# Message passing with one 48-node batch per PSUM bank instead of two 42-node batches

## The chip, the cores and the metric

The kernel runs on one core of one Trainium2 chip. Its time is the device time of one execution in microseconds. The engines are TensorE (PE; PEld is its loading of weights), VectorE (DVE), ScalarE (ACT), GpSimd (POOL) and SyncE (SP). They run side by side and are ordered by semaphores alone.

## What is computed

The reference is one layer on 3125 nodes with 256 channels and 50,000 edges, sorted by their target node. A layer norm of the nodes goes into two branches, a gated graph network and a polynomial attention, whose sum is added to the input; a mixture of experts (8 experts, the best 2 per node) follows. The change lies in the graph network, for each of 3 edge types and 3 steps:

```python
def _gated_graph_conv(x, src, dst, emask, W, wih, whh, bih, bhh):
    h = x
    for i in range(STEPS):
        m = h @ W[i]
        msg = m[src] * emask[:, None]
        agg = jax.ops.segment_sum(msg, dst, num_segments=N)
        h = _gru_cell(agg, h, wih, whh, bih, bhh)
    return h
```

Each node sums the messages of its incoming edges, of each type apart, and a gated recurrent cell (GRU) makes the node's next state from that sum and the old one.

## The kernel before

The attention runs first (to about 590 us), then the three message-passing steps in `gnn` (about 590 to 2460 us), then the experts in `ffn`.

A step of `gnn` has two kinds of work, woven into each other. The first kind is the summing of messages. The edges, in falling order of target, are cut into 195 batches of 256 edges (two rows of 128) for the main pass. POOL gathers the source nodes' rows by indirect DMA (L1534) into a ring of 12 slots (`ring`). DVE makes a one-hot matrix for a batch (`dve_onehot`, L1377): for each edge a 1 in the column of its target, counted from the batch's lowest target, with one window of DT columns for each edge type, so NKEY = 3 x DT columns. PE multiplies rows by one-hots (`count_batch`, L1152): 8 matmuls a batch (2 rows of edges, high and low half of the values, 2 halves of the channels), which add up in PSUM to the sums for one window of nodes. DVE adds that window to the aggregate `agg` in SBUF at an offset read from a register (`dve_add`, L1374). If a batch's targets didn't fit a window, or came after the group of nodes that needs them had begun, a check at the start would send all batches through a preliminary pass (`dve_pre`, `pe_pre`), one by one; otherwise that pass handles one batch a step.

The second kind is the GRU. The 3136 (padded) nodes are cut into 9 groups, from the highest nodes down: 224 nodes, six of 448, then two of 112. A group has 6 units (3 types x 2 channel halves), a unit has 6 pieces of PE work (`pe_unit`, L1229): state to reset gate, aggregate to reset gate, state to candidate, aggregate to candidate, state to update gate, aggregate to update gate. ACT applies the sigmoids and the tanh, DVE five elementwise operations a unit (reset gate, candidate, difference, weigh, new state).

The order is written out in advance. `gate_plan` works out, from assumed times, how many batches are to be done before each piece; the table is PLAN. `pe_batches` puts those batches ahead of the piece on PE, and `dve_batches` puts the same batches' DVE work (a "step" of DVE for each batch) between the unit's elementwise operations. Both engines take their instructions strictly in this order. A group's second piece waits for the adds that its nodes need (`batches_needed`).

What holds PE and DVE together in the kernel before: three PSUM banks hold two batches each (`HALVES`), six windows of 6 x 42 f32 values in all. PE, at an even batch b, waits until batches through b-5 are added; DVE adds two batches at every even step, once PE is done with both, and each add waits for the add before it. One-hots are made three batches ahead, in seven slots:

```python
if b >= SUMS and b % HALVES == 0:
    e.wait_ge(S["added"], s * MB + b - SUMS + HALVES)
```

Of the kernel before, what the change touches and what calls it, by code (L numbers as in the profile page):

```python
# [6 lines left out]
F16 = mybir.dt.float16  # L7
# [3 lines left out]
ALU = mybir.AluOpType  # L11
# [5 lines left out]
P = 128  # L17
# [4 lines left out]
GW = 4 * PT  # L22
GROUPS = NP // GW
LAST = N - PT * (TILES - 1)
DT = 42
NKEY = TYPES * DT
TYPEKEY = 0.25
NODST = 4000
# [10 lines left out]
SIZES = (2 * PT,) + (GW,) * (GROUPS - 1) + (PT, PT)  # L39
GPU = 6  # L40
LEAD, LANDS, ARRIVES, COUNTS, GATES, SLACK = 17.0, 2.61, 3.5, 0.5, 1.54, 8.0
BANKS, HALVES, KEPT, SURE = 3, 2, 4, 1
SUMS = BANKS * HALVES
AHEAD, HOTS = 3, 7
NULL = 8192.0
MOST = (N - 1) // DT + 1
HEADS, HD = 8, 32
# [129 lines left out]
def mix_moments(nc, A, acc, xnT, ident, ones, q_cols, K, edges, rows_to, cols_to):  # L177

    with ExitStack() as ctx:
# [88 lines left out]
        def dve_edges(e):  # L268
# [28 lines left out]
            step(e.tensor_reduce(most[:, 0:1], span[:, :], AX.X, ALU.max))  # L297
            step(e.tensor_scalar(most[:, 0:1], most[:, 0:1], 0.0, None, ALU.max))
            step(e.tensor_copy(most_i[:, :], most[:, 0:1]))
            step(e.tensor_scalar(most_i[:, :], most_i[:, :], 1, None, ALU.logical_shift_right))  # L300
            step(e.tensor_scalar(most_i[:, :], most_i[:, :], 3121, None, ALU.mult))
            step(e.tensor_scalar(most_i[:, :], most_i[:, :], 16, None, ALU.logical_shift_right))
            step(e.tensor_copy(most[:, 1:2], most_i[:, :]))

            for g in range(NG - 1):
# [725 lines left out]
    return PLAN[p] if p >= 0 else 0  # L1031


def added_by(b):

    if b == MB - 1:
        return MB
    whole = PLAN[0] // HALVES * HALVES if b >= PLAN[0] - 1 else 0
    return max(0, b // HALVES * HALVES - HALVES, whole)


def batches_needed(g):

    return MB if g == NG - 1 else added_by(PLAN[GPU * NU * g] - 1)


def gnn(nc, A, tables, cols, idx0, idx1, keys, bases, main_at, shift, tab, iota_keys, ident, acc_rows, xf, out, lg, ring, landed):

    with ExitStack() as ctx:
        sem = scoped(nc, ctx)  # L1050

        def sb(name, shape, dt=F32):
            return ctx.enter_context(nc.sbuf_tensor(f"g_{name}", shape, dt))

        def ps(name, shape):
            return ctx.enter_context(nc.psum_tensor(f"g_{name}", shape, F32))
        wc = sb("wc", [P, TYPES, KC, 3 * C])
        wh = sb("wh", [P, TYPES, KC, 3 * C])
        bi, bh, brz = (sb(name, [P, TYPES, 6]) for name in ("bi", "bh", "brz"))
        onehot = sb("onehot", [P, HOTS, BATCH, NKEY], F16)  # L1060
        agg = sb("agg", [P, KC * TYPES, NP + DT])
        zero = sb("zero", [P, 1])
        pre_shift = sb("pre_shift", [P, 1])
# [17 lines left out]
        mean = [sb(f"mean{i}", [PT, 2, 2]) for i in range(2)]  # L1081
        inverse = [sb(f"inverse{i}", [PT, 2]) for i in range(2)]
        spread = [sb(f"spread{i}", [PT, 2]) for i in range(2)]
        pbank = [ps(f"pagg{i}", [P, HALVES, KC * TYPES, DT]) for i in range(BANKS)]
        pagg = [pbank[i // HALVES][:, i % HALVES, :, :] for i in range(SUMS)]
        pr, pz, pi, ph = (ps(n, [P, GW]) for n in ("pr", "pz", "pi", "ph"))
        bank = ps("ptr", [P, 2 * C])
        ptr = bank[0:PT, :].rearrange("p (c n) -> p c n", c=2)
# [112 lines left out]
        def pe_range(e, s, first, end):  # L1201
            for b in range(first, end):
                e.wait_ge(S["onehot"], s * MB + b + 1)
                if b >= SUMS and b % HALVES == 0:
                    e.wait_ge(S["added"], s * MB + b - SUMS + HALVES)
                e.wait_ge(landed[b % SLABS], landings(s, b))
                count_batch(e, pagg[b % SUMS], ring[:, b % SLABS, :, :], onehot[:, b % HOTS, :, :], S["batch"])

        def pe_unit(e, s, v):
            q = s * UNITS + v  # L1210
# [134 lines left out]
        def dve_pre(e, s):  # L1345
            rounds, number = pre_rounds(e)
            step = counted(e, V[s]["set"], 0)
            step(e.memset(pre_shift[:, :], 0.0))
            step(e.tensor_copy(pre_at[:, :], bases[:, :]))
            idx = idx1 if s else idx0  # L1350
            with e.Fori(0, rounds) as r:
                with e.Fori(0, number) as b:
                    e.tensor_copy(pre_idx[:, :], idx[:, bass.ds(b * BATCH + FIRST, BATCH)]).then_inc(V[s]["idx"], 1)
                    e.scalar_tensor_tensor(out=onehot[:, 0, :, :], in0=iota_keys[:, :].unsqueeze(1).to_broadcast([P, BATCH, NKEY]), scalar=pre_shift[:, 0:1],
                                           in1=keys[:, bass.ds(b * BATCH, BATCH)].unsqueeze(2).to_broadcast([P, BATCH, NKEY]), op0=ALU.add, op1=ALU.is_equal).then_inc(V[s]["onehot"], 1)
                    e.tensor_copy(pre_now[:, :], pre_at[0:1, bass.ds(b, 1)]).then_inc(V[s]["now"], 1)
                    e.wait_ge(V[s]["now"], r * NB + b + 1)
                    e.sem_inc(V[s]["seen"], 1)
                    o = e.value_load(pre_now[0:1, 0:1], min_val=0, max_val=NP)
                    e.wait_ge(S["cleared"], NG * (s + 1))  # L1360
                    e.wait_ge(V[s]["batch"], r * NB + b + 1)
                    e.tensor_tensor(agg[:, :, bass.ds(o, DT)], agg[:, :, bass.ds(o, DT)], pagg[0], ALU.add).then_inc(V[s]["added"], 1)
                    e.wait_ge(V[s]["added"], r * NB + b + 1)
                step = counted(e, V[s]["set"], r * 2 + 2)
                step(e.tensor_scalar(pre_shift[:, :], pre_shift[:, :], float(DT), None, ALU.add))
                step(e.tensor_scalar(pre_at[:, :], pre_at[:, :], DT, NP, ALU.add, ALU.min))  # L1366
            e.sem_inc(V[s]["done"], 1)

        def dve_add(e, s, b):
            o = e.value_load(main_at[0:1, b + 1:b + 2], min_val=0, max_val=NP)  # L1370
            e.wait_ge(S["batch"], s * MB + min(MB, b // HALVES * HALVES + HALVES))
            if b:
                e.wait_ge(S["added"], s * MB + b)
            e.tensor_tensor(agg[:, :, bass.ds(o, DT)], agg[:, :, bass.ds(o, DT)], pagg[b % SUMS], ALU.add).then_inc(S["added"], 1)  # L1374

        def dve_onehot(e, s, b):
            e.scalar_tensor_tensor(out=onehot[:, b % HOTS, :, :], in0=iota_keys[:, :].unsqueeze(1).to_broadcast([P, BATCH, NKEY]), scalar=shift[:, 0:1],  # L1377
                                   in1=keys[:, BATCH * (b + 1):BATCH * (b + 2)].unsqueeze(2).to_broadcast([P, BATCH, NKEY]), op0=ALU.add, op1=ALU.is_equal).then_inc(S["onehot"], 1)

        def dve_batches(e, s, p):  # L1380
            for b in range(batches_before(p - 1), batches_before(p)):
                for i in range(added_by(b - 1), added_by(b)):
                    dve_add(e, s, i)
                if b == 0:
                    for i in range(AHEAD):
                        dve_onehot(e, s, i)
                if b + AHEAD < MB:
                    dve_onehot(e, s, b + AHEAD)

        def dve_lo(e, s, v):  # L1390
            if last(s) or turn_after(s, v) is None:
# [627 lines left out]
```

## Time and profile before

| | us |
|---|---|
| median of 3 runs | 2934.21 (2933.14 to 2939.38) |
| the profiled execution | 2940.72 |
| its span, first to last instruction | 2938.9 |
| PE busy | 2586.9 (88%) |
| DVE busy | 1568.0 (53%) |
| POOL busy | 1399.4 (48%) |
| mean granted clock of TensorE | 0.935 of full speed |

The span is cut into stretches by what the code does in them; a share over the whole span is a mean over stages with different limits. In the message-passing steps the stretches 690 to 1140, 1320 to 1772 and 1956 to 2399 us are the middles of the three steps; between them lie the ends of steps, with the narrow groups, and the beginnings, where the weights are multiplied together and the first batches come in. Idle time ahead of an instruction is put down to the semaphore that ended it; "issue" means that none did.

### The profile page before, as it was taken

What the parts mean: (1) busy time and instruction counts of PE and PEld (TensorE: products, weight loads), DVE (VectorE), ACT (ScalarE), POOL (GpSimd) and SP (SyncE); (2) the same over time, 40 slices, a digit from 0 to 9 for tenths busy, and PEclk for the clock granted to TensorE, in tenths of its full rate; (3) what the DMA queues carried; (4) which work ended last, traced back from release to release, by engine and by line L of the source; (5) the groups of instructions that cost most, each with busy time, mean ns of one, the idle gap of its engine ahead of it and who ended that gap; (6) DMA issues with size and microseconds to landing.
All of it is one profiled execution on the core that took longest, in us unless ns stands there. A gap on an engine that the chain in (4) does not pass through costs nothing. (4 is left out here: it accounts for less than half of the span.)

```text
span 2938.9 us, 43315 instructions
## 1 busy us (share of the span) xinstructions
PE 2586.9 (88%) x14149; PEld 1695.6 (58%) x14149; DVE 1568.0 (53%) x3221; ACT 689.4 (23%) x1507; POOL 1399.4 (48%) x1430
## 2 busy tenths in 40 slices
PE   4898899879999998679999997689999986699998
PEld 3533555465555556465555557555555555699997
DVE  6798867535555555236555555356767777411111
ACT  2312000111111112111111112112222223254443
POOL 0000500046666664656666664666667660144443
PEclk8899899989999999789999998789999997799999
DMA  4400766344444443434444443434444431223322
GB/s 118 152 1 1 259 226 225 122 128 138 133 146 146 145 132 102 147 98 141 145 135 145 145 133 113 131 115 120 130 131 134 118 107 53 68 63 94 91 64 31
DMA packets 201771, 354.49 MB, mean 121 GB/s; under 512 B 36808, under 2 KB 156691, under 8 KB 201462
## 3 DMA queue, kind: packets, MB, share of 16 engines
q0 software_dynamic: 66864, 167.97, 20.9%
q1 hardware_dynamic: 130770, 180.06, 18.6%
q10 hardware_dynamic: 3956, 4.19, 0.6%
q8 instruction: 97, 1.59, 0.2%
q14 instruction: 84, 0.69, 0.1%
HBM read 286.04 MB, written 66.61 MB: 120 GB/s over the span
## 5 line engine op out<-in xcount | busy, mean ns | idle before, releaser
L1534 POOL DMA_INDIRECT xnT<-h_rows,idx x780 | 783.7, 1005 | 387.7 <-issue 204.2
L1152 PEld LDWEIGHTS g_pagg<-g_onehot,xnT 128*128 128x128 f16 x4680 | 314.4, 99 | 305.1 <-issue 295.3
L1534 POOL DMA_INDIRECT xnT<-xn_rows,idx x366 | 366.1, 1000 | 196.1 <-issue 96.1
L1152 PE MATMUL g_pagg<-g_onehot,xnT 128*128 128x126 f16 x4680 | 375.9, 220 | 92.9 <-issue 91.7
L1374 DVE TENSOR_TENSOR g_agg<-g_agg,g_pagg 128x252 f32 x585 | 243.9, 417 | 295.1 <-remote 109.1
L1377 DVE SCALAR_TENSOR_TENSOR g_onehot<-iota_keys,shift,keys 128x252 f16<-128x252 f16 x585 | 270.2, 475 | 0.8 <-DVE g_pre_at L1366 0.3
L1229 PE MATMUL g_pr<-g_agg,g_wc 128*128 128x448 f32 (+2 forms) x648 | 239.7, 491 | 31.3 <-DVE g_agg L1374 24.1
L1325 ACT ACTIVATE g_nT<-g_t,g_bi 128x448 f32<-128x448 f32 (+2 forms) x162 | 94.8, 585 | 655.4 <-DVE g_t L1475 416.1
L1229 PE MATMUL g_pr<-g_hT,g_wh 128*128 128x448 f32 (+2 forms) x648 | 240.0, 495 | 8.3 <-issue 6.4
L1229 PE MATMUL g_pz<-g_hT,g_wh 128*128 128x448 f32 (+2 forms) x648 | 234.9, 485 | 9.7 <-issue 5.2
L1229 PE MATMUL g_pi<-g_agg,g_wc 128*128 128x448 f32 (+2 forms) x648 | 231.8, 478 | 12.2 <-issue 10.1
L1468 DVE SCALAR_TENSOR_TENSOR g_t<-g_ph,g_bh,g_rz 128x448 f32<-128x448 f32 (+2 forms) x162 | 93.7, 579 | 268.5 <-remote 183.7
L1229 PE MATMUL g_pz<-g_agg,g_wc 128*128 128x448 f32 (+2 forms) x648 | 230.2, 476 | 5.8 <-issue 5.7
L1229 PE MATMUL g_ph<-g_hT,g_wh 128*128 128x448 f32 (+2 forms) x648 | 231.5, 480 | 2.0 <-issue 1.8
L1985 DVE TENSOR_TENSOR f_ys<-f_bank,f_b 128x256 f32<-128x256 f32 x53 | 22.5, 425 | 340.5 <-PE f_bank L1940 269.5
L1933 PEld LDWEIGHTS f_bank<-f_slotsT,f_w 128*128 128x128 f32 x1696 | 199.1, 193 | 4.1 <-issue 1.5
L1933 PE MATMUL f_bank<-f_slotsT,f_w 128*128 x1696 | 199.4, 276 | 1.1 <-ACT f_slotsT L1950 1.1
L1958 ACT ACTIVATE f_hid<-f_bank,f_b 128x128 f32<-128x128 f32 x424 | 155.0, 367 | 177.5 <-PE f_bank L1933 145.7
L1940 PE MATMUL f_bank<-f_w,f_hid 128*128 128x256 f32 x848 | 191.8, 379 | 0.0
L1319 ACT ACTIVATE g_rz<-g_pr,g_brz 128x448 f32<-128x448 f32 (+2 forms) x162 | 89.1, 550 | 411.6 <-remote 253.3
L1940 PEld LDWEIGHTS f_bank<-f_w,f_hid 128*128 128x128 f32 x848 | 157.0, 190 | 19.2
L1229 PEld LDWEIGHTS g_pr<-g_agg,g_wc 128*128 128x128 f32 x648 | 115.5, 205 | 90.3 <-issue 63.3
(360 smaller groups left out, 3409.3 us busy)
## 6 DMA issues: line engine op xcount, KB each, us to landing
ma_R<-q_cols SPq DMA_DIRECT2D x27, 896.0 KB, 9.9
f_w<-in_L_ffn_W SPq DMA_DIRECT2D x16, 1024.0 KB, 7.8
h_cols<-g_hn SPq DMA_DIRECT2D x36, 448.0 KB
h_rows<-g_rows SPq DMA_DIRECT2D x36, 448.0 KB
g_hT<-h_cols SPq DMA_DIRECT2D x36, 448.0 KB
mix_R<-q_cols SPq DMA_DIRECT2D x15, 896.0 KB, 9.9
xnT<-h_rows,idx POOLq DMA_INDIRECT x780
ma_R<-q_cols SPq DMA_DIRECT2D x9, 1120.0 KB
```

Source lines behind the costliest of these rows:

```text
L1152: mm = e.matmul(pg[:, k * TYPES:(k + 1) * TYPES, :].rearrange("p t d -> p (t d)"), rows[:, c, o:o + P], hot[:, c, :], start=(c == 0 and pa ...
L1229: mm = e.matmul(p[:, 0:W], w, x, start=(first and k == 0), stop=(final and k == KC - 1), skip_group_check=True)
L1319: e.activation(rT[:, 0:W], pr[:, 0:W], ACT.Sigmoid, bias=brz[:, t, m:m + 1]).then_inc(S["r"], 1)
L1325: e.activation(nT[:, 0:W], t1[:, 0:W], ACT.Tanh, bias=bi[:, t, 4 + m:5 + m]).then_inc(S["n"], 1)
L1374: e.tensor_tensor(agg[:, :, bass.ds(o, DT)], agg[:, :, bass.ds(o, DT)], pagg[b % SUMS], ALU.add).then_inc(S["added"], 1)
L1377: e.scalar_tensor_tensor(out=onehot[:, b % HOTS, :, :], in0=iota_keys[:, :].unsqueeze(1).to_broadcast([P, BATCH, NKEY]), scalar=shift[:, 0:1],
L1468: e.scalar_tensor_tensor(out=t1[:, 0:W], in0=ph[:, 0:W], scalar=bh[:, t, 4 + m:5 + m], in1=rT[:, 0:W], op0=ALU.add, op1=ALU.mult).then_inc ...
L1534: e.indirect_dma_start(ring[:, b % SLABS, c, :], None, tables[s], bass.IndirectOffsetOnAxis(ap=idx[:, o:o + 1], axis=0)).then_inc(landed[b ...
L1933: mm = e.matmul(p1[m % 4], w1[:, x % 2, k, m * P:(m + 1) * P], slotsT[:, k, bass.ds(t * ST, ST)], start=(k == 0), stop=(k == KC - 1))
L1940: mm = e.matmul(p2, hid[:, m, :], w2[:, x % 2, m, :], start=(m == 0), stop=(m == HC - 1))
L1958: e.activation(hid[:, m, :], p1[m % 4], ACT.Gelu, bias=b1[:, x, m:m + 1]).then_inc(S["hidden"], 1)
L1985: e.tensor_tensor(ys[:, :], p2, b2[:, x, :], ALU.add).then_inc(S["plain"], 1)
```

## The change

The window of a batch grows from 42 to 48 nodes. A PSUM bank then holds one batch, and there are three such windows in place of six. PE waits, at every batch b from the third, for the add of batch b-3. DVE's step b adds batch b-3 alone and makes the one-hot of batch b+1, in one of four slots. At the end of the lead (PLAN[0] batches) and of the step the last three are added together. The plan takes one batch less ahead of each group (KEPT 3 in place of 4), and the integer division that counts preliminary passes is by 48.

```diff
-DT = 42
+DT = 48
-BANKS, HALVES, KEPT, SURE = 3, 2, 4, 1
-SUMS = BANKS * HALVES
-AHEAD, HOTS = 3, 7
+BANKS, KEPT, SURE = 3, 3, 1
...
-    return MB if g == NG - 1 else added_by(PLAN[GPU * NU * g] - 1)
+    return MB if g == NG - 1 else PLAN[GPU * NU * g] - (KEPT if g else 0)
...
-        onehot = sb("onehot", [P, HOTS, BATCH, NKEY], F16)
+        onehot = sb("onehot", [P, 4, BATCH, NKEY], F16)
...
-        pbank = [ps(f"pagg{i}", [P, HALVES, KC * TYPES, DT]) for i in range(BANKS)]
-        pagg = [pbank[i // HALVES][:, i % HALVES, :, :] for i in range(SUMS)]
+        pagg = [ps(f"pagg{i}", [P, KC * TYPES, DT]) for i in range(BANKS)]
...
-                if b >= SUMS and b % HALVES == 0:
-                    e.wait_ge(S["added"], s * MB + b - SUMS + HALVES)
+                if b >= BANKS:
+                    e.wait_ge(S["added"], s * MB + b - BANKS + 1)
...
-            e.wait_ge(S["batch"], s * MB + min(MB, b // HALVES * HALVES + HALVES))
+            e.wait_ge(S["batch"], s * MB + b + 1)
...
             for b in range(batches_before(p - 1), batches_before(p)):
-                for i in range(added_by(b - 1), added_by(b)):
-                    dve_add(e, s, i)
+                if b >= BANKS and not PLAN[0] <= b < PLAN[0] + BANKS:
+                    dve_add(e, s, b - BANKS)
                 if b == 0:
-                    for i in range(AHEAD):
-                        dve_onehot(e, s, i)
-                if b + AHEAD < MB:
-                    dve_onehot(e, s, b + AHEAD)
+                    dve_onehot(e, s, 0)
+                if b + 1 < MB:
+                    dve_onehot(e, s, b + 1)
+                if b in (PLAN[0] - 1, MB - 1):
+                    for i in range(BANKS):
+                        dve_add(e, s, b - BANKS + 1 + i)
```

## Rows read from the trace of the kernel before

**Rows 1.** The page, part 1: each engine's busy us (share of the span) and instructions.
```profile
PE 2586.9 (88%) x14149; PEld 1695.6 (58%) x14149; DVE 1568.0 (53%) x3221; ACT 689.4 (23%) x1507; POOL 1399.4 (48%) x1430
```

**Rows 2.** Stretches of the steps: length, busy us, granted clock, DMA share, GB/s.
```profile
690.00:1140.00 450.00, 422.29 (x2205) 241.18 (x2206) 247.16 (x519) 85.79 (x140) 306.73 (x304) 0.98 0.46 140
1140.00:1212.00 72.00, 55.99 (x428) 49.95 (x428) 33.34 (x106) 18.34 (x50) 32.30 (x26) 0.83 0.38 114
1320.00:1772.00 452.00, 423.68 (x2219) 240.09 (x2218) 249.06 (x523) 87.31 (x143) 305.11 (x305) 0.99 0.46 139
1956.00:2399.00 443.00, 417.84 (x2190) 238.93 (x2189) 314.00 (x717) 105.61 (x168) 306.06 (x298) 0.97 0.42 122
```

**Rows 3.** Waits, 590 to 2460 us: who waits for whom, us, times, longest.
```profile
PE g_pagg L1152 <- issue: 91.7, 120, 4.2
PE g_pr L1229 <- DVE g_agg L1374: 24.1, 6, 8.0
POOL xnT L1534 <- PE g_pagg L1152: 121.8, 63, 15.0
DVE g_agg L1374 <- DVE g_agg L1374: 65.7, 171, 1.0
```

**Rows 4.** Groups by line and form: count, busy us, mean ns, idle before, its enders.
```profile
L1152 PE MATMUL g_pagg<-g_onehot,xnT 128*128 128x126 f16 x4680 | 375.9, 220 | 92.9 <-issue 91.7
L1377 DVE SCALAR_TENSOR_TENSOR g_onehot<-iota_keys,shift,keys 128x252 f16<-128x252 f16 x585 | 270.2, 475 | 0.8 <-DVE g_pre_at L1366 0.3 <-issue 0.3
L1374 DVE TENSOR_TENSOR g_agg<-g_agg,g_pagg 128x252 f32 x585 | 243.9, 417 | 295.1 <-remote 109.1 <-issue 74.1 <-DVE g_agg L1374 65.7
L1475 DVE TENSOR_TENSOR g_t<-g_t,g_pi 128x448 f32<-128x448 f32 x108 | 66.6, 617 | 59.0 <-remote 53.0 <-PE g_pi L1229 5.8
```

**Rows 5.** PE in order of time: start, us, what, count, idle before.
```profile
1565.89 0.61 PE L1152 MATMUL g_pagg<-g_onehot,xnT 128*128 128x126 f16 x8
1566.33 1.72 PE L1229 MATMUL g_ph<-g_hT,g_wh 128*128 128x448 f32 x4
1567.89 1.67 PE L1229 MATMUL g_pi<-g_agg,g_wc 128*128 128x448 f32 x4
1569.39 0.60 PE L1152 MATMUL g_pagg<-g_onehot,xnT 128*128 128x126 f16 x8
1569.83 1.72 PE L1229 MATMUL g_pz<-g_hT,g_wh 128*128 128x448 f32 x4
1571.39 0.61 PE L1152 MATMUL g_pagg<-g_onehot,xnT 128*128 128x126 f16 x8
...
1576.94 1.04 PE L1152 MATMUL g_pagg<-g_onehot,xnT 128*128 128x126 f16 x8
1577.79 2.58 PE L1229 MATMUL g_pr<-g_hT,g_wh 128*128 128x448 f32 x4
...
1182.53 0.61 PE L1229 MATMUL g_pr<-g_agg,g_wc 128*128 128x112 f32 x4
1182.98 0.61 PE L1229 MATMUL g_ph<-g_hT,g_wh 128*128 128x112 f32 x4
...
2601.97 3.73 PE L1933 MATMUL f_bank<-f_slotsT,f_w 128*128 x32
2605.54 0.38 PE L1764 MATMUL f_bank<-ident,f_xg 128*128 128x128 f32 x2
```

**Rows 6.** DVE and ACT in order of time, around 1560 to 1580 us.
```profile
1576.09 0.68 DVE L1468 SCALAR_TENSOR_TENSOR g_t<-g_ph,g_bh,g_rz 128x448 f32<-128x448 f32 x1 [11.06 <-issue]
1576.90 0.42 DVE L1374 TENSOR_TENSOR g_agg<-g_agg,g_pagg 128x252 f32 x1
1577.74 0.42 DVE L1374 TENSOR_TENSOR g_agg<-g_agg,g_pagg 128x252 f32 x1 [0.41 <-DVE g_agg L1374]
...
1568.30 0.63 ACT L1319 ACTIVATE g_rz<-g_pr,g_brz 128x448 f32<-128x448 f32 x1 [5.04 <-remote]
```

**Rows 7.** PE's batch and DVE's one-hot: first and last large case of 53.
```profile
687.57 0.61 PE L1152 MATMUL g_pagg<-g_onehot,xnT 128*128 128x126 f16 x8
693.93 0.87 DVE L1377 SCALAR_TENSOR_TENSOR g_onehot<-iota_keys,shift,keys 128x252 f16<-128x252 f16 x2
...
2442.61 0.61 PE L1152 MATMUL g_pagg<-g_onehot,xnT 128*128 128x126 f16 x8
2448.17 0.47 DVE L1377 SCALAR_TENSOR_TENSOR g_onehot<-iota_keys,shift,keys 128x252 f16<-128x252 f16 x1
```

**Rows 8.** The first step's last batch and adds; a bunch of three batches.
```profile
1169.85 0.60 PE L1152 MATMUL g_pagg<-g_onehot,xnT 128*128 128x126 f16 x8 [1.02 <-issue]
1172.62 0.42 DVE L1374 TENSOR_TENSOR g_agg<-g_agg,g_pagg 128x252 f32 x1 [0.40 <-DVE g_agg L1374]
1173.44 0.42 DVE L1374 TENSOR_TENSOR g_agg<-g_agg,g_pagg 128x252 f32 x1 [0.40 <-DVE g_agg L1374]
1173.91 1.20 PE L1229 MATMUL g_pr<-g_agg,g_wc 128*128 128x112 f32 x4 [2.97 <-DVE g_agg L1374]
...
1300.32 1.50 PE L1152 MATMUL g_pagg<-g_onehot,xnT 128*128 128x126 f16 x24
```

More of the change, by code:

```diff
@@ L299, in dve_edges @@
             step(e.tensor_copy(most_i[:, :], most[:, 0:1]))
-            step(e.tensor_scalar(most_i[:, :], most_i[:, :], 1, None, ALU.logical_shift_right))
-            step(e.tensor_scalar(most_i[:, :], most_i[:, :], 3121, None, ALU.mult))
-            step(e.tensor_scalar(most_i[:, :], most_i[:, :], 16, None, ALU.logical_shift_right))
+            step(e.tensor_scalar(most_i[:, :], most_i[:, :], 4, None, ALU.logical_shift_right))
+            step(e.tensor_scalar(most_i[:, :], most_i[:, :], 171, None, ALU.mult))
+            step(e.tensor_scalar(most_i[:, :], most_i[:, :], 9, None, ALU.logical_shift_right))
             step(e.tensor_copy(most[:, 1:2], most_i[:, :]))
@@ L1031, in batches_before @@
     return PLAN[p] if p >= 0 else 0
[L1034 to L1039, printed above, removed]
 def batches_needed(g):
-    return MB if g == NG - 1 else added_by(PLAN[GPU * NU * g] - 1)
+    return MB if g == NG - 1 else PLAN[GPU * NU * g] - (KEPT if g else 0)
 def gnn(nc, A, tables, cols, idx0, idx1, keys, bases, main_at, shift, tab, iota_keys, ident, acc_rows, xf, out, lg, ring, landed):
@@ L1203, in pe_range @@
                 e.wait_ge(S["onehot"], s * MB + b + 1)
-                if b >= SUMS and b % HALVES == 0:
-                    e.wait_ge(S["added"], s * MB + b - SUMS + HALVES)
+                if b >= BANKS:
+                    e.wait_ge(S["added"], s * MB + b - BANKS + 1)
                 e.wait_ge(landed[b % SLABS], landings(s, b))
-                count_batch(e, pagg[b % SUMS], ring[:, b % SLABS, :, :], onehot[:, b % HOTS, :, :], S["batch"])
+                count_batch(e, pagg[b % BANKS], ring[:, b % SLABS, :, :], onehot[:, b % 4, :, :], S["batch"])
         def pe_unit(e, s, v):
@@ L1361, in dve_pre @@
                     e.wait_ge(V[s]["batch"], r * NB + b + 1)
-                    e.tensor_tensor(agg[:, :, bass.ds(o, DT)], agg[:, :, bass.ds(o, DT)], pagg[0], ALU.add).then_inc(V[s]["added"], 1)
+                    e.tensor_tensor(agg[:, :, bass.ds(o, DT)], agg[:, :, bass.ds(o, DT)], pagg[0][:, :, :], ALU.add).then_inc(V[s]["added"], 1)
                     e.wait_ge(V[s]["added"], r * NB + b + 1)
@@ L1370, in dve_add @@
             o = e.value_load(main_at[0:1, b + 1:b + 2], min_val=0, max_val=NP)
-            e.wait_ge(S["batch"], s * MB + min(MB, b // HALVES * HALVES + HALVES))
+            e.wait_ge(S["batch"], s * MB + b + 1)
             if b:
                 e.wait_ge(S["added"], s * MB + b)
-            e.tensor_tensor(agg[:, :, bass.ds(o, DT)], agg[:, :, bass.ds(o, DT)], pagg[b % SUMS], ALU.add).then_inc(S["added"], 1)
+            e.tensor_tensor(agg[:, :, bass.ds(o, DT)], agg[:, :, bass.ds(o, DT)], pagg[b % BANKS][:, :, :], ALU.add).then_inc(S["added"], 1)
         def dve_onehot(e, s, b):
-            e.scalar_tensor_tensor(out=onehot[:, b % HOTS, :, :], in0=iota_keys[:, :].unsqueeze(1).to_broadcast([P, BATCH, NKEY]), scalar=shift[:, 0:1],
+            e.scalar_tensor_tensor(out=onehot[:, b % 4, :, :], in0=iota_keys[:, :].unsqueeze(1).to_broadcast([P, BATCH, NKEY]), scalar=shift[:, 0:1],
                                    in1=keys[:, BATCH * (b + 1):BATCH * (b + 2)].unsqueeze(2).to_broadcast([P, BATCH, NKEY]), op0=ALU.add, op1=ALU.is_equal).then_inc(S["onehot"], 1)
```

## The prediction

> **What bounds the kernel now.** I read the page first, then a table of stretches, then the message-passing stage instruction by instruction. The page shows TensorE (PE) busy for 88% of the span and VectorE (DVE) for 53% [rows 1]. That share is an average over stages. The change touches only the three message-passing steps, so I cut those out. In the steady part of each step PE is busy 422 of 450 us, 424 of 452 and 418 of 443, at a granted clock of 0.97 to 0.99, which is the upper level of 2.4 GHz; DVE is busy 55%, 55% and 71% of the same time [rows 2]. PE sets the pace there. At the end of a step (1140 to 1212) PE is busy only 56 of 72 us and the clock falls to 0.83 [rows 2]. What little PE waits for in these steps is visible too: 91.7 us ahead of the batches' matmuls, put down to "issue" (no semaphore ended it), and 24.1 us in six waits for adds into the aggregate [rows 3]. So time goes up by whatever is put onto PE, and by any new wait of PE. Work on DVE counts only where it comes too late for PE.
>
> **Columns.** A batch is 8 f16 matmuls of 3 x 42 = 126 columns; they become 3 x 48 = 144. There are 4680 of them in the three steps (585 batches) [rows 4]. The mean of 220 ns in that row is a modelled duration, not a pace, so I take starts. A batch begins at 1565.89 and the next matmul after it at 1566.33: 0.44 us, 55 ns each. Four f32 matmuls of 448 columns go from 1567.89 to 1569.39, 375 ns each; four of 112 columns from 1182.53 to 1182.98, 112 ns each; 32 of 128 columns from 2601.97 to 2605.54, also 112 ns [rows 5]. From 448 columns, 375/448 = 0.837 ns per column, which would be 94 ns at 112; the 112 measured is a floor, and 128 columns have the same one. An f16 matmul of 126 columns at 55 ns is half of the f32 rate (0.419 x 126 = 52.8, and 2 more); the floor halved is 56. So 126 columns stand just at the floor, and 144 are above it: 0.419 x 144 = 60.3. Bounds: 60.3 - 55.5 = 4.8 ns more each (22 us in all), and 55 x 18/126 = 7.9 ns (37 us). I take 6.5 ns, since a small overhead above the column rate shows at 126 as well: 4680 x 6.5 = **30 us**, all on PE where PE is the bound.
>
> The Trainium skill, "TensorE: Matmul & The Clock Gate", section "Back-to-back issue gap", gives a slower and flatter pace for alternating weight loads and matmuls: about 81 ns at 128 columns and 131 at 512. By these figures 18 columns would cost 2.3 ns, 11 us in all, an estimate. The trace disagrees: 55 ns at 126 columns.
>
> **DVE's own work.** Per batch an add of 252 columns takes 417 ns and a one-hot 475 [rows 4]. A tensor-tensor of 448 columns takes 617, so a column costs (617 - 417)/196 = 1.02 ns, and 36 more make 0.454 and 0.512 us: +73 ns per batch, 43 us over 585. Against that, adds now come in pairs, and the second of a pair starts 0.41 us after the first ended (1576.90 + 0.42, next at 1577.74 [rows 6]): 65.7 us of DVE idle time in 171 such gaps [rows 3]. Afterwards a one-hot or another operation stands between two adds and fills the gap. DVE's total is about level, so I count it at nothing; PE being the bound hides it, and if it did not, the net of +43 and -66 would be on DVE, not on PE.
>
> **The lead of DVE over PE.** This is the larger part. Before, PE at batch b needs the one-hot that DVE made three batch-steps earlier, and for an even b the adds through batch b-5, which DVE did two steps earlier. After, PE at batch b waits for add b-3, which DVE makes in its step b, the same one; the one-hot is one step ahead. Queued behind that wait on PE is everything: the batch, then the gate matmuls. In the regular rhythm DVE stands about 2 us ahead, so nothing is lost. But DVE stops now and then: at 1576.09 it begins a reset gate after 11.06 us of idle time, although its two inputs, the matmuls of 1566.33 and ScalarE's gate of 1568.30, were there by 1569; meanwhile PE ran batches at 1569.39 and 1571.39 from the stock of one-hots and free banks, and stopped only briefly itself [rows 5, 6]. In the new order the batch at 1571.39 needs an add that DVE can't begin before about 1577.
>
> To size this I paired, for all 585 batches, the first matmul of batch b with the start of the one-hot of b+3, which marks DVE's step b. The new wait costs PE when that one-hot starts later than 0.55 us before the matmul (the add of 0.45 and a signal), for an even b later than 0.2 us after it (its two adds came first, 1.24 us, of which only one remains, and one moved into the odd step). 173 batches have less than 0.45 us of lead; by the finer bound they fall into 53 stretches. Within a stretch DVE catches up, so only the largest shortage of each counts: 30, 30 and 36 us by step, 95 us in all. The first large stretch has the batch at 687.57, whose DVE step shows its one-hot at 693.93 (6.4 us late); the last has the batch at 2442.61, with its one-hot at 2448.17 (5.6) [rows 7]. Bounds: 0 (all of it falls into stops that PE makes anyway, or DVE gets earlier) and 95. Of the 95, 17 lie in the last batches of a step, where PE waits for the adds soon after in any case; a third of these, 6. Of the other 78 I take half, 39, because PE's own 91.7 us of stops at the batches [rows 3] can pass while it waits for DVE. Sum: **45 us**.
>
> **Clock.** After PE's idle time at 1573 to 1577 the batch took 1.04 us instead of 0.61 and the next four matmuls 2.58 instead of 1.72 [rows 5]: 1.3 us per long stop, at the lower level. 19 of the 53 stretches are over 2 us; 19 x 1.3 = 25 at most, nothing at least; I take **10 us**.
>
> **Ends of steps.** After the last batch (1169.85) PE waits until 1173.91 for four more adds with their gaps of 0.40 [rows 8]. With single banks two of these adds are already possible during the last batches. About 1 us less, three times: **-3 us**; bounds 0 and -9 (2.97 each). The bunch of up to seven batches before the second group (24 matmuls in 1.50 us at 1300.32 [rows 8]) is paced by DVE afterwards, 0.97 us a batch instead of 0.5, once the three banks are full; that is in the stretches counted above. The schedule loses one batch ahead of each group (KEPT 4 to 3), with nearly equal adds needed at each group's start; the gathers keep their ring of 12; both at nothing, hidden by the same slack that PE's pace gives the gathers (POOL waits 121.8 us for batches already [rows 3]).
>
> **Sum.** 30 + 45 + 10 - 3 = +82 us on the profiled execution's 2940.7 (span 2938.9), 3023. The median of the runs is 2934.2, 6.5 lower, so 3016.
>
> **Rivals.**
> (a) Columns only. The stops of DVE fall together with PE's, or the simpler order of add and one-hot gives the lead back, and only the 30 us remain, 22 to 37: 2956 to 2971, say 2964. For it: PE's 91.7 us of stops of its own. Against it: at 1569 to 1573 PE worked on while DVE stood. The Trainium skill, "Runtime: NRT & Kernel Launch", section "Instruction fetch mechanics", says that refilling an engine's instructions costs little, "mostly hidden"; by that, DVE's long stops would have to be true waits that move along with PE, which leads here. The 11.06 us above, and PE's 91.7 us that no semaphore ended, speak against it.
> (b) Everything counts: 37 + 95 + 25 = +157 at the very most, 3091; from about +130 on, 3064, I call it this case. For it: DVE is at 71% in the last step. Against: stops coincide.
> (c) Faster. The gap between paired adds is the mechanism: with it gone, DVE reaches the adds that a group's start waits for sooner. The price is at most PE's 24.1 us for adds, 2910, and it decides only if the columns cost nothing, that is if 144 columns still ran at the floor. Against: 60 ns is above 56.
> (d) The change doesn't do what it says: a wider window or the smaller KEPT trips the check that sends all batches through the preliminary pass, one at a time. The batches needed at the starts of groups come out as 9, 24, 45, 72, 98, 124, 150, 177 against 8, 24, 46, 72, 98, 124, 150, 178, nearly the same, and a window of 48 holds what one of 42 holds. Three such passes of 195 batches at well over 2 us each would add more than 1000 us.
>
> **How the numbers follow.** Forecast 3016: 0.52. (a) 0.24, (b) 0.14, (c) or a cancelling mixture 0.09, (d) 0.01. The forecast's own range is 2975 to 3060. The range of 2956 to 3066 takes in (a) and the lower edge of (b). About 0.2%, 6 us, is what a measurement of this kernel can tell from no change. Faster 0.05, within it 0.04, slower 0.91.
>
> **What would show it.** Columns: starts within a batch at 60 to 63 ns, a batch at 0.48 to 0.50 us. DVE: add 0.45, one-hot 0.51, the gap between adds mostly gone. Lead: PE's batches, or the weight loads before them, waiting on adds by DVE, tens of us in all, several of 2 to 6 us, and PE's busy share in the steady stretches down from 94%. Wrong if the spacing stays at 55 ns, or if PE's idle time in the steady stretches does not grow although DVE's stops are still there.

## The result and the profile after

The changed kernel took 2915.55 us (median of 8 runs, 2912.17 to 2917.97) against 2934.41 for the kernel before (8 runs): a ratio of 0.9932, 95% interval 0.9921 to 0.9943. It is 19 us faster; the prediction was 82 us slower. The profiled span fell from 2938.9 to 2912.7 us.

Page, part 1, of the kernel after, and then its waits from 590 to 2460 us (who waits for whom, us, times, longest); they answer to [rows 1, 3]:

```profile
PE 2583.5 (89%) x14149; PEld 1707.2 (59%) x14149; DVE 1605.6 (55%) x3221; ACT 688.5 (24%) x1507; POOL 1374.4 (47%) x1430
```

```profile
POOL xnT L1525 <- PE g_pagg L1141: 183.4, 97, 15.1
PE g_pagg L1141 <- issue: 125.0, 109, 4.5
...
PE g_pr L1218 <- DVE g_agg L1363: 4.9, 4, 1.7
...
DVE g_agg L1363 <- DVE g_agg L1363: 3.6, 9, 0.7
```

PE's idle time ahead of the batches' matmuls, between batches and inside them together, is 33 us more (91.7 before), and at the starts of groups 19 us less (24.1); DVE's gap between paired adds is gone (65.7). Groups by line, which answer to [rows 4]:

```profile
L1141 PE MATMUL g_pagg<-g_onehot,xnT 128*128 128x144 f16 x4680 | 402.9, 230 | 125.8 <-issue 125.0
L1366 DVE SCALAR_TENSOR_TENSOR g_onehot<-iota_keys,shift,keys 128x288 f16<-128x288 f16 x585 | 299.4, 513 | 0.6 <-issue 0.3 <-DVE g_pre_at L1355 0.3
L1363 DVE TENSOR_TENSOR g_agg<-g_agg,g_pagg 128x288 f32 x585 | 265.4, 454 | 249.4 <-remote 110.9 <-PE g_pagg L1141 61.3 <-issue 56.9
```

The message-passing stage in one row each (length, busy us of PE, PEld, DVE, ACT, POOL, granted clock, DMA share, GB/s), before and then after, and below them the steady stretches and the end of the first step after, which answer to [rows 2]:

```profile
590.00:2500.00 1910.00, 1672.14 (x9280) 1052.27 (x9280) 1054.01 (x2456) 388.14 (x704) 1187.33 (x1175) 0.94 0.42 127
```

```profile
590.00:2473.00 1883.00, 1668.05 (x9280) 1063.23 (x9280) 1092.25 (x2457) 386.91 (x704) 1162.63 (x1175) 0.95 0.43 129
...
690.00:1135.00 445.00, 419.89 (x2177) 243.66 (x2176) 252.60 (x512) 83.00 (x138) 296.14 (x302) 0.98 0.47 141
1290.00:1760.00 470.00, 441.69 (x2279) 256.36 (x2277) 262.92 (x534) 87.72 (x145) 309.30 (x317) 0.97 0.45 138
1935.00:2380.00 445.00, 420.54 (x2203) 244.56 (x2201) 325.53 (x717) 106.74 (x168) 299.19 (x301) 0.99 0.42 123
...
1140.00:1212.00 72.00, 55.45 (x451) 47.24 (x452) 34.67 (x108) 17.37 (x48) 38.96 (x33) 0.92 0.44 134
```

The whole gain, 27 us in these two executions, lies in this stage. A second execution of the kernel before (b_same, below) spends 13 us less in it than this one; by two executions of each kernel the gain is 20 us. The stage's matmuls became wider and yet PE's busy time did not rise (1668 against 1672), and PE is busy 94% of the steady stretches as before. Something that PE lost elsewhere came back.

The start of the second step shows the new order. First before, then after; PE and DVE in order of time, with the idle time ahead in brackets:

```profile
1241.99 0.87 DVE L1377 SCALAR_TENSOR_TENSOR g_onehot<-iota_keys,shift,keys 128x252 f16<-128x252 f16 x2
1242.18 0.33 PE L1152 MATMUL g_pagg<-g_onehot,xnT 128*128 128x126 f16 x3 [0.98 <-issue]
1242.88 0.21 PE L1152 MATMUL g_pagg<-g_onehot,xnT 128*128 128x126 f16 x1 [0.37 <-issue]
1243.58 0.21 PE L1152 MATMUL g_pagg<-g_onehot,xnT 128*128 128x126 f16 x1 [0.49 <-issue]
...
1250.19 0.42 DVE L1374 TENSOR_TENSOR g_agg<-g_agg,g_pagg 128x252 f32 x1 [0.40 <-DVE g_agg L1374]
1254.42 0.42 DVE L1374 TENSOR_TENSOR g_agg<-g_agg,g_pagg 128x252 f32 x1 [3.81 <-remote]
1255.61 0.42 DVE L1374 TENSOR_TENSOR g_agg<-g_agg,g_pagg 128x252 f32 x1 [0.78 <-DVE g_agg L1374]
1256.08 1.86 PE L1229 MATMUL g_pr<-g_agg,g_wc 128*128 128x224 f32 x4 [8.04 <-DVE g_agg L1374]
```

```profile
1235.66 0.46 DVE L1363 TENSOR_TENSOR g_agg<-g_agg,g_pagg 128x288 f32 x1 [2.69 <-issue]
1236.22 0.66 PE L1141 MATMUL g_pagg<-g_onehot,xnT 128*128 128x144 f16 x8 [2.91 <-issue]
1240.63 0.46 DVE L1363 TENSOR_TENSOR g_agg<-g_agg,g_pagg 128x288 f32 x1 [4.09 <-remote]
1241.19 1.12 PE L1141 MATMUL g_pagg<-g_onehot,xnT 128*128 128x144 f16 x8 [4.31 <-issue]
...
1244.01 1.86 PE L1218 MATMUL g_pr<-g_agg,g_wc 128*128 128x224 f32 x4
```

Three kinds of PE's idle time are to be seen. Before, stops *inside* a batch, between its eight matmuls, where nothing is waited for (0.98, 0.37, 0.49), and a long wait for adds where the group begins (8.04; in b_same the same wait is 1.5 us). After, waits *ahead of* a batch for an add: 1235.66 + 0.46 = 1236.12, and the batch starts 0.10 us later; 1240.63 + 0.46 = 1241.09, again 0.10. The profile calls them "issue", but the constant 0.10 us names their cause. The group's matmuls then need no further wait.

To add this up I went through every PE instruction from the first matmul of the stage to the first of the expert stage. "Full rate" is what the matmuls would take at the upper clock level with no idle time; "lower clock" is what their spacing has above that while PE isn't idle; the columns add up to the total within 3 us.

| us, one profiled execution each | full rate | idle ahead of a batch | inside a batch | elsewhere | lower clock | stage |
|---|---|---|---|---|---|---|
| before | 1512 | 25 | 74 | 141 | 170 | 1919 |
| before, a second execution (b_same) | 1512 | 21 | 92 | 117 | 168 | 1906 |
| after | 1548 | 105 | 26 | 87 | 130 | 1892 |
| after, a second execution (a_same) | 1548 | 112 | 24 | 78 | 133 | 1892 |

After, 66 of 585 batches start within 0.4 us of the end of add b-3 after more than 0.2 us of idle time: 97 us of new waits. The wider columns add 36. Against these stand 48 to 68 us fewer stops inside batches, 30 to 63 fewer elsewhere, and 35 to 40 less at the lower clock.

### The profile page after: what moved, and what is told of

The parts are those of the page before. It is cut to its first block and busy times, and to the rows that moved or that the text cites. A ratio compares the mean times of both kernels' runs of the same rounds, so it can differ in the third digit from the quotient of the medians.

```text
span 2912.7 us, 43315 instructions
## 1 busy us (share of the span) xinstructions
PE 2583.5 (89%) x14149; PEld 1707.2 (59%) x14149; DVE 1605.6 (55%) x3221; ACT 688.5 (24%) x1507; POOL 1374.4 (47%) x1430
## 5 line engine op out<-in xcount | busy, mean ns | idle before, releaser
L1525 POOL DMA_INDIRECT xnT<-h_rows,idx x780 | 766.3, 982 | 398.6 <-issue 201.9
L1141 PEld LDWEIGHTS g_pagg<-g_onehot,xnT 128*128 128x128 f16 x4680 | 336.4, 100 | 339.4 <-issue 330.2
L1141 PE MATMUL g_pagg<-g_onehot,xnT 128*128 128x144 f16 x4680 | 402.9, 230 | 125.8 <-issue 125.0
L1525 POOL DMA_INDIRECT xnT<-xn_rows,idx x366 | 358.8, 980 | 201.8 <-issue 94.2
L1363 DVE TENSOR_TENSOR g_agg<-g_agg,g_pagg 128x288 f32 x585 | 265.4, 454 | 249.4 <-remote 110.9
L1366 DVE SCALAR_TENSOR_TENSOR g_onehot<-iota_keys,shift,keys 128x288 f16<-128x288 f16 x585 | 299.4, 513 | 0.6 <-issue 0.3
L1218 PE MATMUL g_pr<-g_agg,g_wc 128*128 128x448 f32 (+2 forms) x648 | 230.0, 476 | 11.2 <-issue 5.9
L1218 PE MATMUL g_pr<-g_hT,g_wh 128*128 128x448 f32 (+2 forms) x648 | 229.9, 479 | 1.1 <-ACT g_rz L1308 1.0
L1218 PE MATMUL g_pz<-g_hT,g_wh 128*128 128x448 f32 (+2 forms) x648 | 225.6, 471 | 4.2 <-ACT g_rz L1320 3.6
L1896 POOL DMA_INDIRECT out<-f_ys,f_past x53 | 85.2, 1607 | 143.1 <-DVE f_ys L1978 143.1
```

Of the source, the lines that this page charges most:

```text
L1218: mm = e.matmul(p[:, 0:W], w, x, start=(first and k == 0), stop=(final and k == KC - 1), skip_group_check=True)
L1366: e.scalar_tensor_tensor(out=onehot[:, b % 4, :, :], in0=iota_keys[:, :].unsqueeze(1).to_broadcast([P, BATCH, NKEY]), scalar=shift[:, 0:1] ...
L1525: e.indirect_dma_start(ring[:, b % SLABS, c, :], None, tables[s], bass.IndirectOffsetOnAxis(ap=idx[:, o:o + 1], axis=0)).then_inc(landed[b ...
L1896: e.indirect_dma_start(out[:, :], bass.IndirectOffsetOnAxis(ap=past[:, 0:1], axis=0), ys[:, :], None, bounds_check=N - 1, oob_is_err=False ...
```

## The experiments

Beside the first eight runs the kernel before took 2966 us, beside the others and in the result above 2934 to 2938, so only ratios to the kernel before of the same group of runs are compared; 0.002 is about what they can tell.

**Each part by itself.** The adds one by one, in the kernel before (b_spread):

```diff
-    return max(0, b // HALVES * HALVES - HALVES, whole)
+    return max(0, b - 3, whole)
```

> The kernel before, with its two adds per even step given out one per step (step b adds batch b-4), so that a one-hot stands between them; banks, windows, one-hots and plan as before. Theory A (adds): the 0.41 us gaps between paired adds go (65.7 us of DVE idle to under 15) and with them PE's wait for adds at the starts of groups (24 us to under 8): 2912 to 2920 us. Theories W and P: PE's own stops stay, the gain is at most a few us: 2928 to 2934.

0.9955 (0.9939 to 0.9972): 13 us faster. The gaps between adds went, to 4.8 us. PE's wait for adds at the starts of groups didn't fall below 8 us as theory A wanted: it is 13.3 us here, 24.1 and 14.3 in the two executions of the kernel before.

The plan's kept batches, in the kernel before (b_kept3):

```diff
-BANKS, HALVES, KEPT, SURE = 3, 2, 4, 1
+BANKS, HALVES, KEPT, SURE = 3, 2, 3, 1
```

> The kernel before with only the plan changed (KEPT 3 in place of 4; the adds that a group's start needs follow from it). If the plan is part of the gain, as a_kept4 suggests (its ratio was 0.0025 higher than the full change's): 4 to 10 us less than before. If that difference came from the other chip: within 3 us of before.

0.9958 (0.9942 to 0.9973): 12 us faster, more than either expectation. Neither edit moves only what it names. The first eight groups of a step wait for 8, 24, 46, 72, 98, 124, 150 and 178 adds in the kernel before; b_spread asks for 45 and 177 in place of 46 and 178, and b_kept3 for 44 and 176.

Nearly the reverse is the changed kernel with KEPT 4 (a_kept4). A group still waits there for all but the last three batches ahead of it, so from the second group to the eighth for one add more than in the changed kernel (25, 46, 73 and so on in place of 24, 45, 72):

> The changed kernel with the plan of before (KEPT 4), so one batch more ahead of each group, all else as changed. If the plan made the gain: 2930 or more. Theories W, P and A: within 5 us of 2915.

0.9957 (0.9939 to 0.9974). The change itself, in other groups of runs, is at 0.9932, so KEPT with its add is worth some 7 us there (0.0025), and 12 to 15 against the other variants of the changed kernel among the first eight runs (0.9908, 0.9918, below).

The short lead alone, in the kernel before (b_coupled): PE at batch b waits until DVE has made the one-hot of b+3, that is, until DVE has done its step b.

```diff
-                e.wait_ge(S["onehot"], s * MB + b + 1)
+                e.wait_ge(S["onehot"], s * MB + min(MB, b + 1 + AHEAD))
```

> The kernel before, where PE at batch b waits for the one-hot of b+3 in place of that of b, so it waits for DVE's step b as the changed kernel does; columns, banks, adds and plan as before. Theory W: new waits at the batches (25 us to 70 or more) and fewer own stops (74 us inside batches to 40 or less): within 10 us of 2934. Theory P, and the prediction's own term for the lead: the stops stay and the waits come on top: 2965 to 2990.

1.0024 (1.0012 to 1.0037): 7 us slower. PE's waits in it:

```profile
PE g_pagg L1152 <- issue: 100.5, 97, 5.4
PE g_pagg L1152 <- DVE g_onehot L1377: 74.8, 44, 5.4
```

75 us of waits that carry DVE's name, and 139 us of idle time ahead of batches by my sums, against 24 to 27 in b_spread and b_kept3 among the same runs. They cost 7 (4 to 11 by the interval). Idle time inside batches is 52 us in place of 101 or 102, and elsewhere 90 in place of 128 to 132. The waits stand largely in the place of PE's own stops, as theory W has it, though not down to its 40 us inside batches. This experiment refutes the prediction's price for the lead.

The changed kernel with batches of 42 nodes (a_dt42: `DT = 42` and the constants of the division as before), with one-hots three ahead in seven slots (a_hot3), and with both (a_42_hot3):

> The changed kernel with windows of 42 nodes again (126 columns), all else as changed. Theory W (waits feed the stops): PE's own stops, which no semaphore ends, became fewer because PE now waits at the batches; the narrower columns then give back their 31 us in full: about 2885 us, stops inside batches staying near 26 us. Theory P (pace): the stops became fewer because a batch of 144 columns lasts longer; with 126 columns they come back (towards 74 us inside batches) and the time stays within 8 us of 2915. Theory A (adds) says nothing different from W here.

> The changed kernel with one-hots three batches ahead in seven slots, adds as changed. If PE's new waits are for the adds alone: the same as the change, ratio 0.991 to 0.995 to before. If the one-hot one step ahead holds PE up: waits at the batches fall from 105 us to under 60 and the ratio is below 0.990.

> The changed kernel with windows of 42 nodes and one-hots three batches ahead: single banks, one add per step and the new plan, without the wider columns and the short lead of the one-hots. If both are small costs of their own (a_dt42 had ratio 0.9918, a_hot3 0.9908): ratio 0.987 to 0.990, the fastest of all. If the columns and the lead only exchange stops for waits: 0.990 to 0.993.

0.9918 (0.99 to 0.9935), 0.9908 (0.9887 to 0.9929) and 0.9933 (0.9914 to 0.9952). The full return of the columns' work that theory W foresaw for a_dt42 (2885 us, a ratio of 0.983) didn't come. In a_hot3 the idle time ahead of batches is 118 us, not under 60: it is the adds that PE waits for. The last ran beside the unchanged changed kernel (a_same):

> The changed kernel, unchanged, on the chip of the experiments. Ratio 0.991 to 0.996 as on the first chip. Theory W (waits stand in for stops): PE's idle time at the first matmul of a batch is 80 us or more above that of the kernel before, and its idle time inside batches and ahead of other matmuls is lower by as much or more.

0.9934 (0.9918 to 0.9951), no different from it. To take the 18 columns and the short one-hot lead back gains nothing that can be measured: 36 us of matmul time for nothing. In the traces of the two, what a_42_hot3 saves comes back as 20 us more idle time and 23 us more at the lower clock. In a_same the idle time ahead of batches is 87 us or more above that of the kernel before, and the idle time inside batches and elsewhere is 107 us or more below, as theory W has it.

Then the two parts that gained, together, in the kernel before (b_spread_kept3):

> The kernel before with its adds spread one to a batch and KEPT 3: the two parts that gave 0.9955 and 0.9958 alone. If they add up: 0.991, a gain of 25 us, and the change's other parts (coupling, columns) cost about 6 us. If they act on the same microseconds, the waits at the starts of groups: 0.994 to 0.996.

0.9936 (0.9919 to 0.9953): the change's whole gain, with the old banks, the old columns and the old lead. The parts don't quite add up (12 + 13 would be 25); together they ask for still fewer adds at a group's start (23, 44, 71 and so on from the second group). Its matmuls start near those of the changed kernel: the second group of the second step at 1297.3 us (before 1308.2, in b_same 1304.1, after 1299.2), the third of the last step at 1992.3 (2012.8, 2005.2, 1990.2), the stage's end at 2480.5 (2501.1, 2489.9, 2473.6).

From the aggregate's first use in the second group to that in the eighth, the three steps together, it takes 1381 us, the kernel before 1385 and 1380; the rest of the stage takes 518 us, before 534 and 526. So its gain comes at the ends and starts of steps and with the first group of a step. The changed kernel takes 1376 and 1373 us in these steady groups and 517 and 519 in the rest, so 4 to 12 us of its gain lie within the steady groups. By which path the two parts gain isn't shown: PE's wait for adds at the starts of groups is 16.8 us in b_spread_kept3, no shorter than the 14.3 of b_same.

**Whether PE's work counts.** The first matmul of a batch issued twice, before (b_nine) and after (a_nine), and one of the eight left out (b_seven):

```diff
+            e.matmul(pg[:, 0:TYPES, :].rearrange("p t d -> p (t d)"), rows[:, 0, 0:P], hot[:, 0, :], start=True, stop=False, skip_group_check=True)
             for c in range(BATCH):
```

> The kernel before with the first of a batch's eight matmuls issued twice (126 columns more per batch): 585 x 55 ns = 32 us more work on PE, no other edit. If PE's work counts in full, as the prediction had it: +32 us, ratio 1.011, and PE's own stops (about 210 us in the stage, inside batches and elsewhere) as before. If PE's own stops give way to any work: between 0 and +12 us, ratio 1.000 to 1.004, and the stops 20 to 32 us lower.

> The kernel before with one of a batch's eight matmuls left out (a quarter of the second chunk's contribution is missing from the aggregate): 32 us less work on PE. If PE's work counts in full: -32 us, ratio 0.989. If the stops give way to work, they come back as the work goes: between 0 and -12 us, ratio 0.996 to 1.000, and PE's own stops 20 to 32 us higher.

> The changed kernel with the first of a batch's eight matmuls issued twice (144 columns): 585 x 62 ns = 36 us more work on PE. If PE's work counts in full: 36 us above the changed kernel, ratio to the kernel before 1.0055. If it takes the place of waits for adds (97 us in the profile of the changed kernel) and of stops: 0 to 12 us above it, 0.993 to 0.997.

1.0029 (1.0019 to 1.0039), 0.9972 (0.996 to 0.9985) and 0.9937 (0.9922 to 0.9951). 32 us more or less on PE moved the end by 8 us either way, a quarter; on the changed kernel 36 us moved it by 1 or 2, which can't be told from nothing. In the steady groups, where PE is busiest, the time doesn't follow PE's work at all: b_seven takes 1376 us there with 1192 us of matmuls at full rate, the kernel before 1385 and 1380 with 1217, b_nine 1379 with 1242, the changed kernel 1376 and 1373 with 1246, a_nine 1376 with 1275. Idle time and time at the lower clock make up the difference. The stage in b_nine, and then in a_nine, columns as above:

```profile
590.00:2500.00 1910.00, 1692.28 (x9872) 1076.60 (x9870) 1056.52 (x2461) 390.68 (x705) 1190.59 (x1176) 0.95 0.42 128
```

```profile
590.00:2476.00 1886.00, 1691.21 (x9868) 1094.70 (x9868) 1092.12 (x2457) 390.99 (x704) 1182.45 (x1175) 0.96 0.42 129
```

PE's busy time rises by 20 and 23 us, not by 32 and 36, as the time at the lower clock falls by 10 to 16 us; the rest comes out of idle time, 238 to 218 us before and 215 to 195 after. In b_seven full-rate work is 32 us less, idle time 16 more and time at the lower clock 3 more.

**Whether DVE's or ScalarE's work counts.** One more DVE operation ahead of each one-hot (b_dve: `e.tensor_scalar(extra[:, x % 4, :], iota_keys[:, :], 1.0, None, ALU.add)`), and one more ScalarE operation ahead of each reset gate (b_act: `e.activation(extra[:, 0:W], zero[:, 0:1].to_broadcast([P, W]), ACT.Copy)`):

> The kernel before with one more DVE operation ahead of each one-hot (126 columns into scratch; some 0.1 to 0.25 us each by the 0.42 us of an add of 252, so 60 to 150 us of DVE work in all). If DVE sets the pace in these steps: the full amount, 60 to 150 us. If only DVE's lead counts, as with the spread adds (66 us of gaps gone gave 13): a fifth of it, 12 to 30 us, with the wait of PE for adds at the groups' starts above 24 us. If DVE has room everywhere: within 6 us.

> The kernel before with one more ScalarE operation of 448 columns into scratch between the wait for the reset gate's matmul and the gate itself, 162 times; about 0.6 us each by the 0.63 us of the gate, so 97 us on the chain from PE over ScalarE to DVE. If that chain sets the pace: +60 to +97 us, ratio 1.02 to 1.033. If the chain has room: within 10 us, and PE's idle time unchanged.

1.0001 (0.9987 to 1.0014) and 0.9999 (0.9991 to 1.0008). The added groups, b_dve and then b_act (its 448-column form, 108 of 162):

```profile
L1381 DVE TENSOR_SCALAR g_extra<-iota_keys 128x126 f16<-128x126 f16 x585 | 125.5, 215 | 0.8 <-issue 0.6
```

```profile
L1322 ACT ACTIVATE g_extra<-g_zero 128x448 f16<-128x448 f32 x108 | 62.0, 574 | 302.4 <-remote 223.5 <-PE g_pr L1230 71.9 <-issue 7.0
```

125 us on DVE and 80 us (62.0 + 10.5 + 7.0) on the chain from PE over ScalarE to DVE cost nothing. Neither engine's pace bounds this stage.

**What the stops are not.** Eight more semaphore increments on PE ahead of each batch (b_pad), the kernel before as it is once more (b_same), and the main gathers cut to 32 of 128 rows, so that most of the gathered data is missing, before (b_gather32) and after (a_gather32):

```diff
+                for i in range(8):
+                    e.sem_inc(S["pad"], 1)
```

```diff
-e.indirect_dma_start(ring[:, b % SLABS, c, :], None, tables[s], bass.IndirectOffsetOnAxis(ap=idx[:, o:o + 1], axis=0))
+e.indirect_dma_start(ring[0:32, b % SLABS, c, :], None, tables[s], bass.IndirectOffsetOnAxis(ap=idx[0:32, o:o + 1], axis=0))
```

> The kernel before with 8 more semaphore increments on PE ahead of each batch (4680 in all), which nothing waits for: PE's arithmetic is the same, its instruction stream longer. If PE's own stops are instructions that arrive late, they grow: over 60 us more inside batches and elsewhere, 3020 us or more. If they have another cause, the increments pass while the matmuls ahead of them still run: within 15 us of before.

> The kernel before, unchanged, profiled on the chip of the experiments, so that traces are compared on one chip. Here the kernel before takes about 2966 us in place of 2934. If the difference between the chips lies in the stops that no semaphore ends, PE's stops inside batches are near 100 us here (74 on the first chip); if it lies in the stages outside the message passing, they are near 74.

> The kernel before with each gather of the main pass cut from 128 rows of 512 values to 32 (the other rows stay what an earlier gather left): the same instructions and waits, a quarter of the gather traffic. Theory G: the stops that no semaphore ends come from the gathers' traffic, which holds up the engines' instructions; then PE's stops inside batches fall from 74 us to under 25. Otherwise they stay over 60 us and come from the instruction stream itself.

> The changed kernel with the same cut of the gathers. Under theory G no stops are left that waits or a slower pace could replace, so the columns show in full and the change is slower than the kernel before with the same cut, by 15 to 40 us. If the stops stay, it is faster by 10 to 25 us, as with full gathers.

b_pad: 1.0054 (1.0033 to 1.0074), 16 us for 4680 instructions, 3.4 ns each and far from the 60 us or more that late instructions would have cost. They show as idle time ahead of batches (52 us, 21 to 25 without them); idle time inside batches is 71 (74 and 92 without) and elsewhere 121 (141 and 117). A longer stream of instructions doesn't make the stops. The page also lists the transfers that bring instructions (queue, packets, MB, share of 16 engines' span), first before and then in b_pad:

```profile
q8 instruction: 97, 1.59, 0.2%
```

```profile
q8 instruction: 114, 1.87, 0.3%
```

The count follows PE's instructions (93 in b_seven, 102 in b_nine), so this queue carries PE's stream. In the kernel before, PE stops inside batches and elsewhere for 10% of the 4 us after such a transfer begins, and for 11% of the rest of the stage: the stops don't go with the transfers.

b_same took 2930.6 us in its one execution, and so doesn't tell where the longer time of 2966 us lies. It shows how far two executions of one kernel differ in the table above: 13 us in the stage, with 24 us less "elsewhere" and 18 more inside batches.

b_gather32: 1.0036 (1.002 to 1.0052); a_gather32: 1.0008 (0.9991 to 1.0024). The page's row of the gathers' queue in b_gather32 (packets, MB, share of 16 engines' span):

```profile
q0 software_dynamic: 48528, 55.31, 8.0%
```

A third of the queue's bytes, and neither kernel became faster; on the changed kernel the cut cost 0.7 to 0.8% against its own 0.9932. With it the change is 8 us faster, a little less than the 10 to 25 expected. Idle time inside batches is 79 us in b_gather32, and idle time ahead of batches 97 us in a_gather32. That gather traffic makes the stops, or the waits, is refuted. Why smaller gathers are slower stays open.

## Why the prediction was wrong

**What bounds the kernel.** "Time goes up by whatever is put onto PE" is the step that failed first. It was read from PE's 94% busy in steady stretches. But that share holds time at the lower clock, and the stops within it give way: at full rate PE needs 1217 of 1385 us in the steady groups, 88%, and by the table 1512 of 1919 in the stage, 79%. b_nine and b_seven put a price on a microsecond of PE's work in this stage: a quarter of one, and after the change next to nothing; in the steady groups, where the prediction set the full price, the time did not follow the work at all. That a busy share is an average was said of the stages, and then not applied to the steady stretch itself.

**Columns.** The size was right. A batch after the change starts at 1564.44 us and the next matmul at 1564.94, 62 ns each, within the 60 to 63 that the prediction named; the full-rate sum rose by 36 us where 30 was taken and 37 was the bound. The Trainium skill, "TensorE: Matmul & The Clock Gate", section "Back-to-back issue gap", has about 81 ns at 128 columns for such pairs; this trace is below it at 144 too. Rows of the changed kernel's PE:

```profile
1564.44 0.66 PE L1141 MATMUL g_pagg<-g_onehot,xnT 128*128 128x144 f16 x8
1564.94 1.72 PE L1218 MATMUL g_pr<-g_hT,g_wh 128*128 128x448 f32 x4
```

Only the price was wrong: a_42_hot3 against a_same shows that the 36 us do not reach the end.

**DVE's own work.** 0.454 and 0.513 us as forecast, the gaps gone, and zero was the right price: b_dve adds 125 us to DVE for nothing.

**The lead of DVE over PE.** The mechanism came as described and at the full size of its upper bound: 97 us in 66 waits, where 95 us in 53 stretches were worked out and 45 taken. The term failed in what these waits cost. Half of 78 us was to be absorbed by PE's own stops; b_coupled, in the kernel before, shows that all but some 7 us is. By the prediction's own sign of being wrong, PE's idle time in the steady groups didn't grow: 86 and 83 us before, 74 and 73 after. Direct overlap can't be all of it: in the kernel before, only some 53 us of PE's idle time falls into stretches where DVE is too late for the new wait. The stops also become fewer once PE waits more. The traces show that they do with waits (b_coupled), and that PE's whole idle time falls with more work (197 us in a_nine, 217 and 214 without it); not why.

**Clock.** The sign was wrong: +10 was taken, and time at the lower clock fell by 35 to 40 us. The prediction charged every new wait with a slow start behind it, and credited neither the stops that went nor the wider matmuls. Which of these counts isn't shown in full: a_42_hot3, with waits as long and the old columns, stands between, at some 152 us (about 130 after, 170 before). In the stretch 1140 to 1212 the granted clock rose from 0.83 to 0.92 [rows 2].

**Ends of steps, and the plan.** Here lay the gain. -3 us was taken (bound -9) for adds that come one by one, and nothing for KEPT. By themselves they are worth 13 and 12 us in the kernel before, together 19, the whole result. The end of the first step after the change, which answers to [rows 8]:

```profile
1166.19 0.46 DVE L1363 TENSOR_TENSOR g_agg<-g_agg,g_pagg 128x288 f32 x1 [0.36 <-DVE g_agg L1363]
1167.01 0.46 DVE L1363 TENSOR_TENSOR g_agg<-g_agg,g_pagg 128x288 f32 x1 [0.37 <-DVE g_agg L1363]
1167.52 0.70 PE L1218 MATMUL g_pr<-g_agg,g_wc 128*128 128x112 f32 x4 [1.27 <-DVE g_agg L1363]
```

PE waits 1.27 us for the last adds instead of 2.97, and gets there 6.4 us earlier (1173.91 before). Over the three steps this wait is 5 us shorter, where 3 were taken; in b_spread_kept3 it stays as long as before. So most of the gain is something else. That less stands between PE and a group's first matmuls, with one batch fewer kept ahead and fewer adds asked for, fits the runs; it isn't shown.

**The rivals.** (a) had the right idea for the stops, that they fall together, and too high a floor, since its 30 us of columns cost nothing either. (c) had the sign, and a bound of -24 that held; its condition, that the columns cost nothing, was met, though not because 144 columns run at the floor. Its mechanism isn't borne out: PE's wait for adds is 24.1 us in one execution of the kernel before and 14.3 in the next (b_same), 4.9 and 6.3 after, but 16.8 in b_spread_kept3, which is as fast. The wait can be a part of the changed kernel's gain; the bound was met in part by luck.

The prediction drew its argument against the Trainium skill's rule that refilling instructions is "mostly hidden" ("Runtime: NRT & Kernel Launch", section "Instruction fetch mechanics") from DVE's stop of 11.06 us and PE's 91.7 us of stops. b_pad takes the part about PE away: 4680 more instructions on PE cost 3.4 ns each and leave the stops as they were, which agrees with the rule.

**What stays open.** What makes PE stop inside a batch, why the stops shrink when PE waits and its idle time when it works more, what paces the steady groups, and by which path the adds and the plan gain. Work of DVE and ScalarE, gather traffic and the length of PE's stream were each moved and are not what makes the stops (inside batches 86 us in b_dve and 84 in b_act, 74 and 92 without). That the stops have one cause with DVE's and POOL's idle time is only suggested: while PE stops, DVE is idle some 69% of the time (45% at random) and POOL some 60% (38%).

## What to carry to other kernels

A busy share of 94% on one engine is no proof that its work sets the time: issue one of its instructions twice, or leave one out, and see how much of it arrives at the end; here it was a quarter, and in the steady groups nothing. A new wait must be priced against the idle time that the engine has without it, measured by a kernel that adds that wait and nothing else, before it is put into a sum at half its size. And a small change of order at the few places where a stage begins and ends can be worth more than what happens in its steady part 585 times.

## What the runs showed of the hardware

PE stands for up to 2.6 us between two matmuls of one batch, with no semaphore between them: 113 times and 74 us in the kernel before, 38 times and 26 us after. A matmul more or less per batch moves the granted clock of the stage by 0.01, upwards with more work (0.93 in b_seven, 0.94 before, 0.95 in b_nine; 0.95 after, 0.96 in a_nine), so that some of the added work pays for itself. After the change, each of the 66 batches that waited for an add starts 0.10 us after the add's end. Semaphore increments on PE that nobody waits for cost 3.4 ns each. The kernel before took 1% longer beside the first eight runs (2966 against 2934 to 2938 us); these ran on two chips, and one with the same number shows 2935 us beside the last two, so that the chip alone doesn't explain it.
